# The first hop's table in a GNN kernel: x copied memory to memory by ScalarE, table stores on two queues, fewer free slots for dense rounds

## The chip, the cores and the metric

One core of one Trainium2 chip runs the kernel. The metric is the device time of one execution in microseconds (us). Engines are named as in the profile: PE is TensorE, DVE VectorE, ACT ScalarE, POOL GpSimd, SP the sync engine; SPq and ACTq are the issues of DMAs on the queues of SP and ScalarE.

## What is computed

Four graph layers over N = 100,000 nodes of 64 features and E = 50,000 edges (src, dst), dst sorted:

```python
edge_index = jnp.stack([src, dst])
x = _layernorm(x + _L0_gnn_ref(x, edge_index, edge_weight, ...))
x = _layernorm(x + _L1_gnn_ref(x, edge_index, ...))
x = _layernorm(x + _L2_gnn_ref(x, edge_index, edge_weight1, ...))
x = _layernorm(x + _L3_gnn_ref(x, edge_index, ...))
```

The change lies in the first layer, whose convolution has five hops, `h[col] = sum(norm * h[row])`, with a norm from the degree of both ends: `norm = dis[row] * edge_weight * dis[col]`.

## The kernel before, in words

Edges lie as 128 partitions of T = 391, one edge per partition and column; eight columns make a group, and there are NG = 49 groups. A hop gathers, for each column, 128 rows by an indirect DMA of POOL (line 725), so one group is eight gathers. VectorE multiplies by the norm (L755) and adds rows of the same destination (L769, L779), and SP stores the sums of the group (L1487).

Most nodes are no destination. For them the whole result needs only their own features. That is the dense work: 98 blocks of 1,024 nodes, in three lanes of one block each; a round of a lane has 57 steps, one step being one operation of one engine (transposes L437 and copy L447 first), and lane l starts 19 steps behind lane l - 1. All engines walk the same list of steps, by `steps.to(n)`, which issues every step below n. The first 17 rounds of each lane (1,007 = 17 x 57 + 2 x 19 steps) are spread evenly over slots: FREE slots ahead of the first hop and 49 for each of the four hops, so `early(slot) = (slot + 1)/SLOTS x 1,007` with SLOTS = 196 + FREE. With FREE = 24 VectorE, ScalarE and TensorE pass step 109.9 before slot 0 of the first hop. SP walks them too: it loads dense_in (L590) and stores results (L463), each behind a wait for the step.

The stage ahead of the first hop does these things:

- POOL gathers x at each edge's destination (`xc_gpsimd`) into six ring buffers, and SP stores each group into xc (L1482). POOL waits for the store of group g - 6 before it gathers group g.
- DVE, PE and ACT work out degrees and a table for every node, its place and its norm factor. The edges' four planes go to HBM and come back turned (`planes_scalar`, L1089 and L1094). Then come 31 rounds of matmuls (L1137), whose products ScalarE moves in 16 table moves (L1166, in `table_scalar`).
- The first hop gathers from x66, rows of 66 numbers: place, factor and the 64 features. SP writes the features: x_in loads a block of x into SBUF beside two constant columns (L1461), x_out stores whole rows of 264 bytes (L1468). Three buffers take turns; four blocks are passed ahead of each store to xc. When all are written, ScalarE stores the table over the first two columns, 98 stores of 1,024 pieces of 8 bytes (`table_store`, L1246).
- Weights: SP loads them (L213, `weights_sync`); ScalarE copies some products to where they are used (`weights_spread`, L263 to L269, behind chain 11, and `weights_spread_linear`, L276, lpair, behind chain 63). VectorE waits for both before its last step, and `weights_ready` lets PE and ACT begin dense rounds.
- POOL waits for all table stores and all xc stores before it gathers for the first hop.

SP's loop over the groups before, with the dense steps beginning behind group 26's store:

```python
for g in range(NG):
    for b in range(4 * g, min(DB, 4 * g + 4)):
        if b + 2 < DB:
            x_in(b + 2)
        x_out(b)
    i = g % RING
    e.wait_ge(*xc_got[i](16 * K8 * (g // RING + 1)))
    e.dma_start(columns(xc, g), flat(ring[i])...)
    steps.to(early(g - (NG - FREE) - 1))
```

Of the kernel before, what the change touches and what calls it, by code (L numbers as in the profile page):

```python
# [6 lines left out]
I32 = mybir.dt.int32  # L7
# [3 lines left out]
N = 100000  # L11
# [8 lines left out]
K8 = 8  # L20
# [85 lines left out]
def bass_gnn_resnorm(nc, x, src, dst, edge_weight, edge_weight1, W0, b0, W1, b1, W_sl, b_sl, W_sr, Wg_l, bg_l,  # L106
# [477 lines left out]
    def node_rows(b):  # L584

        return b * BLOCK, min(P, (N - b * BLOCK) // K8)
# [358 lines left out]
    def main():  # L945
        with ExitStack() as ctx:
# [8 lines left out]
            xs = [a[:].rearrange("p k s d -> p (k s d)")[:, 0:K8 * XW].rearrange("p (k d) -> p k d", d=XW) for a in both]  # L955
# [62 lines left out]
            xs_in = [sem(f"x_in{i}", 16 * len(range(i, DB, 3))) for i in range(3)]  # L1018
            xs_out = [sem(f"x_out{i}", 16 * len(range(i, DB, 3))) for i in range(3)]
# [23 lines left out]
            FREE = 24  # L1043
# [42 lines left out]
            def planes_scalar(e):  # L1086
                e.wait_ge(*iv(V["rounded"]))
                for v in range(4):
                    e.dma_start(plane_rows[v:v + 1, :].rearrange("a (p t) -> p (a t)", t=T), planes[v][:, 0:T]  # L1089
                                ).then_inc(planes_out.handle, 16)  # L1090
                e.wait_ge(*planes_out(64))
                for c in range(4):
                    n = tiles_in(c)
                    e.dma_start(tile_rows[0:n, :, c, :], plane_rows.rearrange("v (i e) -> i v e", e=P)[c * P:c * P + n, :, :]  # L1094
                                ).then_inc(planes_in.handle, 16)

# [56 lines left out]
            def table_scalar(e):  # L1153
                for m in range(NCH):
                    for c, q in rounds_at(m):
                        sums_copy(e, 4 * c + q)
                    if m % 2 == 0 and m < NCH - 1:
                        continue
                    b = m // 2
                    c, n = b // 4, (m % 2 + 1) * PER  # L1160
                    e.wait_ge(*told(m + 1))
                    if c >= 2 and b % 4 == 0:
                        e.wait_ge(*turned_o(4 * (c - 1)))
                    bank = PS[5 + b % 2][:, 0:n * 2 * K8].rearrange("p (s k) -> p k s", k=2 * K8)
                    for q in range(4):
                        o = e.copy(sums_of(c, q)[:, :, b % 4 * 32:b % 4 * 32 + n], bank[:, 4 * q:4 * q + 4, :])  # L1166
                    o.then_inc(moved_o.handle, 1)
                for n in range(12, 16):
                    sums_copy(e, n)
# [70 lines left out]
            def table_store(e):  # L1240
                e.wait_ge(*tv(6))
                for i in range(3):
                    e.wait_ge(*xs_out[i](16 * len(range(i, DB, 3))))
                for b in range(DB):
                    at, n = node_rows(b)
                    e.dma_start(x66_rows[at:at + n * K8, 0:2].rearrange("(p k) v -> p k v", k=K8), table[0:n, b, :, :]  # L1246
                                ).then_inc(table_put.handle, 16)
# [165 lines left out]
            with nc.Block() as block:  # L1413
                @block.gpsimd
                def _(e):
# [7 lines left out]
                    e.wait_ge(*table_put(16 * DB))  # L1423
                    for i in range(RING):
                        e.wait_ge(*xc_put[i](16 * in_slots(RING, lambda g: 1)[i]))
# [10 lines left out]
                def _(e):  # L1436
# [18 lines left out]
                    weights_sync(e)  # L1455

                    def x_in(b):
                        i = b % 3
                        at, n = node_rows(b)
                        e.wait_ge(*xs_out[i](16 * (b // 3)))  # L1460
                        e.dma_start(xs[i][0:n, :, 2:XW], x[at:at + n * K8, :].rearrange("(p k) d -> p k d", k=K8)  # L1461
                                    ).then_inc(xs_in[i].handle, 16)

                    def x_out(b):
                        i = b % 3
                        at, n = node_rows(b)
                        e.wait_ge(*xs_in[i](16 * (b // 3 + 1)))
                        e.dma_start(x66_rows[at:at + n * K8, :].rearrange("(p k) d -> p k d", k=K8), xs[i][0:n, :, :]  # L1468
                                    ).then_inc(xs_out[i].handle, 16)


                    steps = early_steps(dense_sync, e)
                    x_in(0)
                    x_in(1)
                    for g in range(NG):
                        for b in range(4 * g, min(DB, 4 * g + 4)):
                            if b + 2 < DB:
                                x_in(b + 2)
                            x_out(b)
                        i = g % RING  # L1480
                        e.wait_ge(*xc_got[i](16 * K8 * (g // RING + 1)))
# [123 lines left out]
                def _(e):  # L1605
                    e.wait_ge(*iv(V["kept"]))
                    e.activation(r_[:, 0:T], r_[:, 0:T], ACT.Sqrt).then_inc(ia.handle, 1)
                    e.preload_act_table_set("natural_log_exp_and_others")
                    planes_scalar(e)
                    table_scalar(e)  # L1610
                    weights_spread(e)
                    table_store(e)
                    weights_spread_linear(e)
# [26 lines left out]
                def _(e):  # L1640
# [7 lines left out]
                    for i in range(3):  # L1648
                        e.memset(xs[i][:, :, 0].bitcast(I32), ABSENT)
                        e.memset(xs[i][:, :, 1], 0.0)  # L1650
# [929 lines left out]
```

## Time and profile before

| | us |
|---|---|
| runs | 11,555.10, 11,603.72, 11,606.37 |
| median | 11,603.72 |
| profiled execution | 11,593.01 |
| its span, first to last instruction | 11,591.3 |
| PE busy in the span | 6,323.2 (55%) |
| DVE busy | 5,651.1 (49%) |
| ACT busy | 3,196.8 (28%) |
| POOL busy | 6,445.2 (56%) |

The first hop's first gather is 879 us after the start; before it lies the stage that the change rewrites. POOL is busy with the indirect DMAs alone, and a busy share is the mean over stages with different limits, so the stage has to be read from its own stretch: from waits, from windows (the share of the DMA engines and the GB/s stand last in a row of a window), and from the timelines of single engines, in which a row gives start, duration and instruction, and in brackets the idle time before it and what ended it.

### The profile page before, as it was taken

What the parts mean: (1) busy time and instruction counts of PE and PEld (TensorE: products, weight loads), DVE (VectorE), ACT (ScalarE), POOL (GpSimd) and SP (SyncE); (2) the same over time, 40 slices, a digit from 0 to 9 for tenths busy, and PEclk for the clock granted to TensorE, in tenths of its full rate; (3) what the DMA queues carried; (4) which work ended last, traced back from release to release, by engine and by line L of the source; (5) the groups of instructions that cost most, each with busy time, mean ns of one, the idle gap of its engine ahead of it and who ended that gap; (6) DMA issues with size and microseconds to landing.
All of it is one profiled execution on the core that took longest, in us unless ns stands there. A gap on an engine that the chain in (4) does not pass through costs nothing. (4 is left out here: it accounts for less than half of the span.)

```text
span 11591.3 us, 83526 instructions
## 1 busy us (share of the span) xinstructions
PE 6323.2 (55%) x21491; PEld 3260.4 (28%) x21491; DVE 5651.1 (49%) x16304; ACT 3196.8 (28%) x5481; POOL 6445.2 (56%) x6270
## 2 busy tenths in 40 slices
PE   6434545455456875545454520089676895630377
PEld 5312222222223432222222210033222552310254
DVE  3114545455453545546454566633345883430565
ACT  0022323233232322323232310034333662210143
POOL 4446656565655546566565667566463005657455
PEclk7566767677677986767676755589898996765698
DMA  4742322222225752222222222222232552222343
GB/s 117 133 56 79 91 73 85 65 80 84 72 80 151 214 164 75 85 68 84 70 78 73 86 77 65 65 54 59 49 64 56 168 163 51 64 55 51 85 128 102
DMA packets 1103191, 1018.50 MB, mean 88 GB/s; under 512 B 670469, under 2 KB 726163, under 8 KB 1090167
## 3 DMA queue, kind: packets, MB, share of 16 engines
q1 hardware_dynamic: 797158, 880.41, 24.1%
q0 software_dynamic: 200352, 130.16, 6.4%
q10 hardware_dynamic: 105201, 2.58, 1.4%
q8 instruction: 172, 2.82, 0.1%
q14 instruction: 308, 2.52, 0.1%
HBM read 492.47 MB, written 597.47 MB: 94 GB/s over the span
## 5 line engine op out<-in xcount | busy, mean ns | idle before, releaser
L725 POOL DMA_INDIRECT gathered<-hop,place_of_source x1564 | 1592.4, 1018 | 1085.8 <-issue 478.8
L725 POOL DMA_INDIRECT gathered<-u,place_of_source x1564 | 1632.9, 1044 | 927.8 <-issue 464.4
L779 DVE SCALAR_TENSOR_TENSOR first_node_sum<-sums,ends_first,first_node_sum 128x64 f32<-128x64 f32 x4290 | 1196.8, 279 | 99.9 <-remote 50.1
L725 POOL DMA_INDIRECT gathered<-x,row_of_source x782 | 811.5, 1038 | 545.4 <-issue 228.8
L769 DVE SCALAR_TENSOR_TENSOR sums<-sums,same_as_before,weighted 128x64 f32<-128x64 f32 x3510 | 979.8, 279 | 129.7 <-remote 33.7
L494 PE MATMUL bank<-dense_tmp,mean 128*128 128x512 f32 x980 | 600.8, 729 | 321.6 <-remote 101.0
L725 POOL DMA_INDIRECT gathered<-in_x_dram,dst_index x392 | 396.7, 1012 | 444.4 <-DMA xc<-gathered 327.6
L2461 POOL DMA_INDIRECT out_dram<-lane_out,node_to_write x392 | 391.4, 999 | 378.7 <-ACT lane_out L2380 273.0
L725 POOL DMA_INDIRECT pair<-h_sage,row_of_source x391 | 405.1, 1036 | 316.1 <-issue 137.5
L725 POOL DMA_INDIRECT gathered<-y,place_of_source x391 | 405.3, 1037 | 285.1 <-issue 116.5
L494 PE MATMUL bank<-dense_a,bd_gmean 128*128 128x512 f32 x196 | 188.1, 1060 | 687.3 <-DVE dense_out L487 489.0
L494 PE MATMUL bank<-dense_a,center 128*128 128x512 f32 x588 | 465.4, 886 | 163.9 <-issue 87.6
L725 POOL DMA_INDIRECT gathered<-x_with_place,src_index x391 | 403.4, 1032 | 224.9 <-issue 114.8
L725 POOL DMA_INDIRECT source_row<-x,row_of_source x391 | 402.0, 1028 | 190.8 <-issue 125.7
L486 DVE COPY dense_out<-bank 128x512 f32<-128x512 f32 x196 | 134.8, 688 | 658.6 <-remote 645.0
L455 DVE COPY dense_out<-bank 128x512 f32<-128x512 f32 x294 | 198.3, 686 | 506.1 <-remote 425.1
L505 ACT ACTIVATE dense_tmp<-bank,eps_col 128x512 f32<-128x512 f32 x490 | 330.1, 687 | 371.4 <-remote 215.3
L755 DVE TENSOR_TENSOR weighted<-gathered,bank 128x512 f32<-128x512 f32 (+1 forms) x490 | 332.7, 679 | 204.6 <-DMA gathered<-u,place_of_source 86.7
L725 POOL DMA_INDIRECT first_sum<-head_sums,row_of_first_end x2 | 2.3, 1161 | 728.1 <-DMA head_sums<-head_sums 727.8
L494 PEld LDWEIGHTS bank<-dense_tmp,mean 128*128 128x128 f32 x980 | 206.1, 230 | 686.6 <-issue 274.5
L2503 DVE SCALAR_TENSOR_TENSOR head_sums<-head_sums,same_as_before 128x256 f32<-128x256 f32 x780 | 377.8, 484 | 24.6
L1318 PE MATMUL bank<-w1cat,hidden 128*128 128x384 f32 x784 | 319.9, 555 | 89.0 <-ACT conv_out L1349 66.5
(512 smaller groups left out, 15786.0 us busy)
## 6 DMA issues: line engine op xcount, KB each, us to landing
head_sums<-head_sums SPq DMA_DIRECT2D x98, 1024.0 KB
y<-conv_out SPq DMA_DIRECT2D x294, 256.0 KB
conv_out<-y SPq DMA_DIRECT2D x245, 256.0 KB
hop<-sums SPq DMA_DIRECT2D x196, 256.0 KB
turned<-rows_turned SPq DMA_DIRECT2D x196, 256.0 KB
cat<-turned SPq DMA_DIRECT2D x196, 256.0 KB
u<-conv_out SPq DMA_DIRECT2D x196, 256.0 KB
lane_raw<-x SPq DMA_DIRECT2D x196, 256.0 KB
```

The source lines that it names most:

```text
L455: e.tensor_copy(W.out[b][l][:, :], W.bank[l][0][:, :]).then_inc(W.chain[l].handle, 1)
L486: e.tensor_copy(to[:, :, 0:D], W.bank[l][0][:, :].rearrange("p (k d) -> p k d", d=D))
L494: m = e.matmul(W.bank[l][b][:, :], w, W.b(v, l), start=i == 0, stop=i == len(pairs) - 1)
L505: m = e.activation(W.b(o, l), src_ap, func, bias=v[:, 0:1], scale=scale)
L725: return e.indirect_dma_start(out=into, out_offset=None, in_=tab, in_offset=bass.IndirectOffsetOnAxis(ap=index, axis=0), bounds_check=top, ...
L755: e.tensor_tensor(weighted[g % 2][:, 0:n, :], st.rows_of(g), over(st.weight[:, cols], D), ALU.mult).then_inc(st.weighed.handle, 1)
L769: e.scalar_tensor_tensor(s[:, k, :], b, go[:, t:t + 1], m[:, k, :], ALU.mult, ALU.add).then_inc(st.summed.handle, 1)
L779: e.scalar_tensor_tensor(h, row_, flast[:, t:t + 1], h, ALU.mult, ALU.add).then_inc(st.headed.handle, 1)
L1318: e.matmul(PS[Y_BANKS[y % 3]][:, 0:K6 * D], hid[2 * (g % 2) + k % 2][:, (k // 2) * P:(k // 2 + 1) * P], wts["w1cat"][:].rearrange("p k m - ...
L2461: e.indirect_dma_start(out=out, out_offset=bass.IndirectOffsetOnAxis(ap=scat[:, t:t + 1], axis=0), in_=W.out[0][0][:, k * D:(k + 1) * D], ...
L2503: e.scalar_tensor_tensor(s[:, k, :], b, go[:, t:t + 1], s[:, k, :], ALU.mult, ALU.add).then_inc(summed.handle, 1)
```

## The change

- The passes over x on SP (x_in, x_out) go, with their buffers and constant columns. `x_copy` takes their place: 16 DMAs from x to x66 in memory, each of 6,250 rows of 64 numbers into rows of 66. ScalarE issues one behind each of its 16 table moves. POOL waits for all 16 before the first hop.
- `table_store` takes a range and no longer waits for the rows of x. ScalarE stores blocks 0 to 49, SP the others, three ahead of each xc store from group 29 on.
- The weight loads go from SP to ScalarE, ahead of its first activation; the edge planes from ScalarE to SP; both spreads from ScalarE to SP, ahead of the xc stores of groups 28 and 33.
- FREE goes from 24 to 16, so SP's dense steps begin behind group 34's store, SLOTS is 212 instead of 220, and step 76.0 must be passed before slot 0 of the first hop.

```diff
-            xs_in = [sem(f"x_in{i}", 16 * len(range(i, DB, 3))) for i in range(3)]
-            xs_out = [sem(f"x_out{i}", 16 * len(range(i, DB, 3))) for i in range(3)]
+            COPIES, ON_SCALAR, PER_GROUP = 16, 50, 3
+            SPREAD, LINEAR, STORE = 28, 33, 29
+            x_copied = sem("x_copied", 16 * COPIES)
...
-            FREE = 24
+            FREE = 16
...
-            def planes_scalar(e):
+            def planes_sync(e):
...
+            def x_copy(e, i):
+                a, b = i * N // COPIES, (i + 1) * N // COPIES
+                e.dma_start(x66_rows[a:b, 2:XW], x[a:b, :]).then_inc(x_copied.handle, 16)
...
                     o.then_inc(moved_o.handle, 1)
+                    x_copy(e, b)
...
-            def table_store(e):
+            def table_store(e, lo, hi):
                 e.wait_ge(*tv(6))
-                for i in range(3):
-                    e.wait_ge(*xs_out[i](16 * len(range(i, DB, 3))))
-                for b in range(DB):
+                for b in range(lo, hi):
...
                     e.wait_ge(*table_put(16 * DB))
+                    e.wait_ge(*x_copied(16 * COPIES))
...
-                    weights_sync(e)
...
+                    planes_sync(e)
 
                     steps = early_steps(dense_sync, e)
-                    x_in(0)
-                    x_in(1)
                     for g in range(NG):
-                        for b in range(4 * g, min(DB, 4 * g + 4)):
-                            if b + 2 < DB:
-                                x_in(b + 2)
-                            x_out(b)
                         i = g % RING
+                        if g == SPREAD:
+                            weights_spread(e)
+                        elif g == LINEAR:
+                            weights_spread_linear(e)
+                        if g >= STORE:
+                            at = ON_SCALAR + (g - STORE) * PER_GROUP
+                            table_store(e, at, min(DB, at + PER_GROUP))
...
                 def _(e):
+                    e.wait_ge(*iv(V["cleared"]))
+                    weights_sync(e)
                     e.wait_ge(*iv(V["kept"]))
                     e.activation(r_[:, 0:T], r_[:, 0:T], ACT.Sqrt).then_inc(ia.handle, 1)
                     e.preload_act_table_set("natural_log_exp_and_others")
-                    planes_scalar(e)
                     table_scalar(e)
-                    weights_spread(e)
-                    table_store(e)
-                    weights_spread_linear(e)
+                    table_store(e, 0, ON_SCALAR)
                     weights_ready(e)
```

On ScalarE, from behind the last full table moves to the first dense copy, the order before is:

```order
L1151 COPY sums_1<-bank 112x512 x4
L263 DMA g3pair<-scr 64x4
L264 DMA g3pair<-scr 64x4
L265 DMA bd_l_1<-s_m_1 64x64
L266 DMA v_bl_1<-scr 64x1
L269 DMA g_stack<-scr 64x64 x4
...
L1246 DMA x_with_place<-conv_out_1 1024x1x2 x97
L1246 DMA x_with_place<-conv_out_1 672x1x2
L276 DMA lpair<-s_lin 64x8 x2
L447 COPY dense_xT_1<-bank 128x512
```

and with the change, from the last but one table move:

```order
L1099 DMA x_with_place<-in_x_dram 6250x64
L1155 COPY sums_1<-bank 128x512
L1170 COPY dense_xT_1<-bank 128x4x16
L1170 COPY dense_yT_1<-bank 128x4x16
L1170 COPY dense_a_1<-bank 128x4x16
L1170 COPY dense_b_1<-bank 128x4x16
L1099 DMA x_with_place<-in_x_dram 6250x64
L1155 COPY sums_1<-bank 112x512 x4
L1249 DMA x_with_place<-conv_out_1 1024x1x2 x50
L447 COPY dense_xT_1<-bank 128x512
```

The spreads and 48 of the 98 table stores have left ScalarE, and a copy of 6,250 rows stands behind each table move.

On SP, from group 25's store to xc on, before (xc_gathered names the ring buffer; 463 and 590 are dense steps):

```order
L1482 DMA xc<-gathered_1 128x512 [waits xc_gathered1]
L1482 DMA xc<-gathered_1 128x512 [waits xc_gathered2]
L590 DMA dense_in_1<-in_x_dram 128x512
L590 DMA dense_in_1<-in_x_dram 128x512 [waits dense0_chain0]
L1482 DMA xc<-gathered_1 128x512 [waits xc_gathered3]
L1482 DMA xc<-gathered_1 128x512 [waits xc_gathered4]
L1482 DMA xc<-gathered_1 128x512 [waits xc_gathered5]
L463 DMA x<-dense_out_1 128x512 [waits dense0_chain0]
```

and with the change, from group 33's linear spread on:

```order
L276 DMA lpair<-s_lin 64x8 [waits chain]
L276 DMA lpair<-s_lin 64x8
L1249 DMA x_with_place<-conv_out_1 1024x1x2 [waits index_vector]
L1249 DMA x_with_place<-conv_out_1 1024x1x2 x2
L1472 DMA xc<-gathered_1 128x512 [waits xc_gathered3]
L1249 DMA x_with_place<-conv_out_1 1024x1x2 [waits index_vector]
L1249 DMA x_with_place<-conv_out_1 1024x1x2 x2
L1472 DMA xc<-gathered_1 128x512 [waits xc_gathered4]
L590 DMA dense_in_1<-in_x_dram 128x512
L590 DMA dense_in_1<-in_x_dram 128x512 [waits dense0_chain0]
L1249 DMA x_with_place<-conv_out_1 1024x1x2 [waits index_vector]
```

SP's first dense wait has moved from behind group 26's store to behind group 34's; ahead of it stand the spreads and table stores. The dense store of step 58 (lane 1) and its like stand before the xc store of group 48.

## Rows read from the trace of the kernel before

**Rows 1.** Waits of POOL to 880 us: engine, line, releaser; total us, times, longest.

```profile
POOL gathered L725 <- DMA xc<-gathered: 353.0, 28, 107.3
```

**Rows 2.** Timeline of POOL: start, duration, line; in brackets idle time before, and releaser.

```profile
18.61 1.18 POOL L725 DMA_INDIRECT gathered<-in_x_dram,dst_index  x1 [5.88 <-DMA dst_index<-in_dst_dram]
...
122.38 1.00 POOL L725 DMA_INDIRECT gathered<-in_x_dram,dst_index  x1 [39.13 <-DMA xc<-gathered]
123.68 1.00 POOL L725 DMA_INDIRECT gathered<-in_x_dram,dst_index  x1 [0.30 <-issue]
...
879.15 1.49 POOL L725 DMA_INDIRECT gathered<-x_with_place,src_index  x1 [25.36 <-DMA xc<-gathered]
```

**Rows 3.** Windows: x passes, a load of x, table stores, first hop, a later stage.

```profile
core 0: us, PE busy (x) PEld busy (x) DVE busy (x) ACT busy (x) POOL busy (x), PEclk, DMA share, GB/s
97.00:511.00 414.00, 303.42 (x1344) 280.56 (x1344) 123.22 (x217) 21.55 (x80) 183.98 (x184) 0.55 0.57 159
114.00:116.00 2.00, 2.00 (x3) 0.69 (x3) 0.00 (x0) 0.00 (x0) 0.00 (x0) 1.00 0.71 182
...
540.00:650.00 110.00, 0.00 (x0) 0.00 (x0) 0.00 (x0) 0.00 (x0) 10.53 (x11) 0.50 1.22 10
879.00:1482.00 603.00, 298.97 (x944) 150.37 (x944) 295.06 (x1014) 178.29 (x299) 403.33 (x391) 0.71 0.31 85
4904.00:5503.00 599.00, 305.98 (x792) 139.67 (x792) 315.22 (x988) 161.40 (x263) 406.35 (x391) 0.70 0.25 76
```

**Rows 4.** Timeline of SP: 127-row load and next issue; weight loads; dense rounds.

```profile
10.38 0.47 SPq L1443 DMA_DIRECT2D src_index<-in_src_dram  x1
10.89 7.14 SPq L1444 DMA_DIRECT2D src_index<-in_src_dram  x1
...
36.37 0.58 SPq L213 DMA_DIRECT2D bd_sl<-in_L_gnn_W_sl_dram  x1
...
96.32 0.60 SPq L213 DMA_DIRECT2D b_row<-in_L_gnn_b_dram  x1
...
513.01 144.43 SPq L590 DMA_DIRECT2D dense_in<-in_x_dram  x2
...
786.99 0.33 SPq L590 DMA_DIRECT2D dense_in<-in_x_dram  x1
```

**Rows 5.** Timeline of ACT: first and fifteenth table move, spread, table stores, dense rounds.

```profile
151.55 0.77 ACT L1166 COPY rows_turned<-bank 128x128 f32<-128x128 f32 x4 [56.86 <-PE bank L1137]
...
372.82 0.27 ACT L1166 COPY dense_xT<-bank 128x128 f32<-128x128 f32 x1 [14.59 <-PE bank L1137]
...
406.87 0.53 ACTq L263 DMA_DIRECT2D g3pair<-scr  x1
...
513.91 136.87 ACTq L1246 DMA_DIRECT2D x_with_place<-conv_out  x98
...
657.18 0.59 ACT L447 COPY dense_xT<-bank 128x512 f32<-128x512 f32 x1 [262.25 <-PE bank L437]
...
846.62 0.59 ACT L447 COPY dense_xT<-bank 128x512 f32<-128x512 f32 x1 [4.95 <-remote]
```

**Rows 6.** Timeline of DVE: table made, weights before and after spreads, hop's first product.

```profile
398.52 0.98 DVE L1237 SCALAR_TENSOR_TENSOR conv_out<-conv_out,cat 128x784 int32<-128x784 f32 x1
...
420.48 0.58 DVE L349 TENSOR_REDUCE t_m<-t_gl 128x64 f32<-128x256 f32 x1 [13.63 <-DMA g_stack<-scr]
...
449.78 0.16 DVE L380 TENSOR_SCALAR s_lin<-bank 64x8 f32<-64x8 f32 x1 [1.96 <-issue]
...
892.57 0.67 DVE L755 TENSOR_TENSOR weighted<-gathered,bank 128x512 f32<-128x512 f32 x1
```

**Rows 7.** All waits, 510 to 880 us: the one that holds the weights.

```profile
DVE t_v L390 <- DMA lpair<-s_lin: 205.1, 1, 205.1
```

**Rows 8.** Waits of DVE in the first hop, 892 to 1523 us.

```profile
DVE dense_out L486 <- remote: 103.5, 15, 14.8
...
DVE bank L751 <- DMA gathered<-x_with_place,src_index: 5.8, 2, 3.7
```

More of the change, by code:

```diff
@@ L953, in main @@
             top_sums = [a[:, :, 1, :] for a in both]
-            xs = [a[:].rearrange("p k s d -> p (k s d)")[:, 0:K8 * XW].rearrange("p (k d) -> p k d", d=XW) for a in both]
             cat = [sb(ctx, f"cat{i}", [P, 2, 2, 512]) for i in range(2)]
@@ L1454, in _ @@
                     e.dma_start(tbefore[0:7, 3:4], col(dst[3 * P * P - 1:390 * P:P])).then_inc(tile_in.handle, 16)
-                    weights_sync(e)
[L1457 to L1469, printed above, removed]
+                    planes_sync(e)
                     steps = early_steps(dense_sync, e)
-                    x_in(0)
-                    x_in(1)
                     for g in range(NG):
-                        for b in range(4 * g, min(DB, 4 * g + 4)):
-                            if b + 2 < DB:
-                                x_in(b + 2)
-                            x_out(b)
                         i = g % RING
+                        if g == SPREAD:
[5 more added lines that the diff above has]
+                            table_store(e, at, min(DB, at + PER_GROUP))
                         e.wait_ge(*xc_got[i](16 * K8 * (g // RING + 1)))
@@ L1647, in _ @@
                         e.memset(ring[i][:], 0.0)
-                    for i in range(3):
-                        e.memset(xs[i][:, :, 0].bitcast(I32), ABSENT)
-                        e.memset(xs[i][:, :, 1], 0.0)
                     e.memset(go[:], 0.0)
```

## Prediction, blind

> **What bounds the kernel now.** I read the waits of POOL first, since POOL issues every gather and the first hop cannot start before its last one of this stage. In the first 880 us POOL waits 353 us, in 28 pieces, until a store to xc has freed one of its six gather buffers; one piece is 107 us long [rows 1]. Its timeline gives the length: 392 gathers from 18.61, the first one of the hop at 879.15, and 1.30 us from one gather to the next where nothing holds it (1.00 of work and 0.30 of issue), so 392 gathers need 511 us and not 860 [rows 2].
>
> Then the windows, for what SP does meanwhile: 97 to 511 us holds the two passes over x (98 blocks, 4.22 us each), and four blocks lie ahead of each store to xc, so a group takes 16.9 us on SP against 10.4 on POOL [rows 3]. In SP's own timeline one row of 144 us follows, an issue of dense_in inside which SP waits for the first dense round [rows 4]. Why that round is late stands on ScalarE and VectorE. The table is complete at 399.5, but ScalarE stores it only from 513.91, because table_store waits for the last x_out; it takes 136.87 us; only behind it does ScalarE issue lpair, and its first dense copy is at 657.18 [rows 5]. VectorE had s_lin ready at 449.9 [rows 6], and then waits 205 us for lpair to land [rows 7]. So two chains hold this stage: SP's x passes until 511, and x passes, table stores, last weights, dense rounds after that. VectorE begins the hop at 892.57 [rows 6]; 110 steps of dense rounds must lie behind it there.
>
> **The change, part by part.**
> 1. The x passes leave SP. Xc stores follow POOL. The gain in POOL's waits is counted in the sum below, by when the hop can start, and not twice.
> 2. ScalarE issues the 16 copies instead, one behind each table move. Moves 1 to 15 are (372.82 - 151.55)/14 = 15.8 us apart [rows 5]; a copy that is shorter hides behind TensorE's rounds. No row has a copy from HBM to HBM. Nearest below: while one block of x is loaded in the same 256-byte pieces, 182 GB/s move [rows 3]; 1.6 MB at that rate is 8.8 us. Nearest above: load and store of x one behind the other, 4.22 us for 1,024 rows [rows 3], so 25.8 us for 6,250. A load of 127 rows (194 KB) blocks the queue's next issue for 7.14 us, 27 GB/s, about a sixteenth of what the others show [rows 4], so the row count decides over how many DMA engines a transfer goes. I take 14 us, ten sixteenths of 182 GB/s, since 6,250 splits evenly into ten and not into sixteen parts. Then the table is not delayed: 0 us, hidden by TensorE; with that cover gone each microsecond above 15.8 costs 15 us, since 15 copies have a move behind them.
>    The Trainium skill (DMA: Bandwidth & Descriptors, "Why a DMA increments its semaphore by 16 and not by 1") gives the largest count up to 16 that divides both slowest dimensions: 10 here. The same page ("Specifications") says that writes below 512 B become read-modify-writes; no row has a 256-byte write, and by that rule the copy would lie nearer the 25.8 us. That is rival A.
> 3. Weight loads go from SP to ScalarE (on SP they run from 36.37 to 96.92 [rows 4], 60 us), ahead of ScalarE's square root. ScalarE has nothing else until then, and begins them some 20 us earlier than SP could. I cost it at nothing; if they run 10 us over, the whole table chain is 10 us later. The edge planes go to SP, which has nothing else: nothing, and SP's first xc store comes behind them, with no x passes in front, so POOL resumes at 122.38 [rows 2] at the latest.
> 4. SP's 16 spread issues stand ahead of xc store 28 and wait for VectorE's chain, which ScalarE met at 406.87 [rows 5]; the last of them had landed by 420.48 [rows 6]. POOL, at 122.38 + 28 x 10.43 = 414 at the latest, needs that store for group 34. So it goes on at about 421, and gathers 34 to 48 end at 421 + 15 x 10.43 = 577 if dense work lets SP store. lpair waits for s_lin, 449.9 [rows 6], and POOL needs xc store 33 only at 473: nothing.
> 5. Table stores need tv(6), 399.5 [rows 6], and no x_out. One costs 136.87/98 = 1.40 us [rows 5], with the DMA share over 1 [rows 3], so two queues share this rate. ScalarE issues 50; SP issues 27 (groups 29 to 37) before its next dense wait. 77 x 1.40 = 108, so ScalarE is free for dense work at 399.5 + 108 = 507. Were each queue free to run at 1.40, it would be 470.
> 6. The dense rounds. Before hop slot 0 VectorE must pass step 24/220 x 1,007 = 109.9 before and 16/212 x 1,007 = 76.0 now. ScalarE's dense copies show steps 1 and 77 at 657.18 and 846.62 [rows 5]: 76 steps are 189 us, so some 187 to pass 76. First product of the hop: 507 + 187 = 694 instead of 892.6, **199 us earlier**. SP's xc store 48 stands behind step 58, which came 130 us after the first dense copy (786.99 - 657.18) [rows 4, 5]: 637, so the hop's first group is gathered by 652, hidden by 42 us.
> 7. 33.9 steps move from the free stretch into four hops, 4.75 instead of 4.58 per slot. In the first hop VectorE is idle 603 - 295 = 308 us [rows 3], and its longest wait is for dense work (103.5 us) while gathers hold it 5.8 us [rows 8]. 49 x 4.58 = 224 steps, so 1.37 us of idle per step: 33.9 x 1.37 = **46 us later**. Bounds: 0, since a later stage with 4.85 steps per slot takes 599 us, no more than the hop's 603 [rows 3]; and 603/224 = 2.7 us per step, 91 us.
>
> Sum: -199 + 46 = -153 us. The profiled execution took 11,593 us, 11 us under the median of the three runs. Predicted: 11,593 - 153 = **11,440 us**.
>
> **Rivals.**
> A, the other side. The copies outrun their cover. ScalarE's queue takes the next copy only when the last one has left it, as the blocked issue behind the 127-row load shows [rows 4]; ScalarE's next table move stands behind the copy; TensorE waits for the moves. Decisive point: at 15.8 + 153/15 = 26 us per copy the gain is gone. At 32 us it is 15 x 16.2 = 243 us late against 153 gained: 11,683. For it: pieces of 256 B written to rows of 264. Against it: 26 us is already what load plus store took with a full wait between them.
> B, the pace. The steps moved into the hops cost their full 2.7 us and ScalarE starts late: 91 instead of 46, and 30 us more of stores and dense rounds that run beside SP's table stores: 11,593 - 199 + 91 + 30 = 11,515. For it: no gather holds VectorE in the hop. Against it: the 599 us of the later stage.
> C, the change does not do what it says: SP stays bound. SP waits for dense steps 37 and 58 inside the stage as before (step 58 let it go at 786.99 [rows 4]), POOL's buffers stay full, and the start of the hop is held by xc stores. With 4.75 steps per group and POOL ahead I see this hidden; if dense work comes 60 us late the gain is 95: 11,500.
> D, better than summed: stores from two queues do not slow each other (470 instead of 507) and the moved steps are free: 153 + 37 + 46 = 236, 11,357.
>
> **How the numbers follow.** My forecast has 0.60 (gain 95 to 215). D has 0.12, B and C 0.12 together, A 0.16, half of it beyond no change. The range leaves out A's far side and the last of D: 11,350 to 11,550; its lower end is D's sum, its upper end a copy of 22 us (11,440 + 15 x 6.2 = 11,533) or B. A measurement of this kernel tells about 0.5%, 58 us, from no change. A gain over 58 us: forecast and D, B and C nearly whole, a little of A: 0.82. Within: 0.10. Slower by more: 0.08.
>
> **What would show it.** Sixteen copies some 16 us apart on ScalarE's queue, and the table complete near 399.5. POOL's waits for xc stores down from 353 us to 60 or less, longest below 40. Table stores from about 400, lpair near 452, first dense copy of ScalarE near 507. First gather of the hop near 640, first product near 694. Stretches from one hop's first gather to the next longer by about 11 us. Wrong would be: table moves more than 16 us apart (A); a first dense copy near 507 with a first product beyond 740, or POOL still waiting over 100 us for xc after 510 (C); hops longer by over 20 us each (B).

## The result, and the profile after

The change makes the kernel slower: 11,710 us (median of 10 runs) beside 11,602 us before, a ratio of 1.010 (95% interval 1.008 to 1.012), where I had forecast 11,440. The profiled execution took 11,711 us. The experiments below ran in other sessions, in which before took 11,371 to 11,407 us and the change again 1.012 (1.009 to 1.015) of it; so runs are compared by their ratio to before in their own session. Dates in traces differ between sessions too: of the same changed kernel, the table is complete at 682.9 us in one and at 663.9 in another, and the hop's first gather comes at 929.7 and at 900.2. A difference of some 30 us between dates of two sessions tells nothing by itself.

The windows of after give the place. Their columns are those of [rows 3].

```profile
core 0: us, PE busy (x) PEld busy (x) DVE busy (x) ACT busy (x) POOL busy (x), PEclk, DMA share, GB/s
144.00:400.00 256.00, 17.28 (x94) 26.77 (x93) 8.64 (x12) 0.77 (x4) 196.01 (x198) 0.50 0.25 52
...
427.00:664.00 237.00, 212.28 (x988) 210.47 (x988) 84.28 (x116) 18.33 (x72) 0.00 (x0) 0.50 0.90 93
930.00:1540.00 610.00, 312.23 (x981) 156.06 (x980) 303.73 (x1038) 187.20 (x312) 401.62 (x391) 0.72 0.31 87
```

From 144 to 400 us TensorE does 94 matmuls. In the same stretch of before it does 1,159, and the granted clock is 0.50, 1.2 GHz, in both (this row is of before):

```profile
144.00:400.00 256.00, 247.36 (x1159) 245.16 (x1159) 97.48 (x137) 21.55 (x80) 120.67 (x122) 0.50 0.56 157
```

What differs is POOL: 198 gathers against 122. TensorE's timeline of after shows how the slow stretch begins.

```profile
138.73 5.28 PE L1141 MATMUL bank<-conv_out,cat 128*128 128x16 f32 x24
145.05 0.19 PE L1141 MATMUL bank<-conv_out,cat 128*128 128x16 f32 x1 [1.04 <-issue]
147.85 0.18 PE L1141 MATMUL bank<-conv_out,cat 128*128 128x16 f32 x1 [2.62 <-issue]
...
404.77 0.19 PE L1141 MATMUL bank<-conv_out,cat 128*128 128x16 f32 x1 [2.61 <-issue]
```

Up to 144 us, 24 matmuls take 5.28 us. After that each takes its 0.19 us, and mostly 2.6 us pass ahead of it, put down to "issue": TensorE waits for nothing that the profile shows. The weight load in between does the same, so TensorE starts one instruction per 1.40 us (176 of the 187 steps between two starts from 145 to 404 us are 1.40). I call this **the crawl**. VectorE's and ScalarE's single instructions take what they took before; they only get nothing to do. POOL's timeline gives the other side.

```profile
113.10 1.00 POOL L725 DMA_INDIRECT gathered<-in_x_dram,dst_index  x1 [30.42 <-DMA xc<-gathered]
...
403.69 1.00 POOL L725 DMA_INDIRECT gathered<-in_x_dram,dst_index  x1 [0.30 <-issue]
706.10 0.99 POOL L725 DMA_INDIRECT gathered<-in_x_dram,dst_index  x1 [301.41 <-DMA xc<-gathered]
...
929.72 0.99 POOL L725 DMA_INDIRECT gathered<-x_with_place,src_index  x1 [19.74 <-DMA xc<-gathered]
```

POOL resumes at 113.10 and issues 224 gathers 1.30 us apart without a break until 404.7. The crawl starts some 30 us into that run and ends about 20 us behind it: TensorE is back at its full rate at 427. Then POOL stands still for 301 us, because SP's spreads ahead of xc store 28 wait for the late table. Its waits to 880 us are nearly those of before in sum (359.8 against 353.0), with 301 in one piece (columns as in [rows 1]):

```profile
POOL gathered L725 <- DMA xc<-gathered: 359.8, 4, 301.4
```

ScalarE's timeline answers to [rows 5].

```profile
277.39 0.27 ACT L1170 COPY rows_turned<-bank 128x128 f32<-128x128 f32 x1 [178.74 <-remote]
...
427.25 0.27 ACT L1170 COPY rows_turned<-bank 128x128 f32<-128x128 f32 x1 [149.09 <-remote]
...
450.89 10.61 ACTq L1099 DMA_DIRECT2D x_with_place<-in_x_dram  x1
...
461.55 0.59 ACT L1155 COPY sums<-bank 128x512 f32<-128x512 f32 x1 [9.89 <-issue]
...
682.93 94.10 ACTq L1249 DMA_DIRECT2D x_with_place<-conv_out  x50
792.28 0.59 ACT L447 COPY dense_xT<-bank 128x512 f32<-128x512 f32 x1 [113.94 <-PE bank L437]
```

The first table move comes at 277 and not 152, the second 150 us later. VectorE's timeline has the table complete, lpair landed, and the hop's first product, as [rows 6] and [rows 7].

```profile
681.92 0.98 DVE L1242 SCALAR_TENSOR_TENSOR conv_out<-conv_out,cat 128x784 int32<-128x784 f32 x1
...
775.64 0.06 DVE L390 MEMSET t_v<- 128x1 f32 x1 [7.27 <-DMA lpair<-s_lin]
...
948.95 0.17 DVE L751 TENSOR_TENSOR bank<-w_times_dis,gathered 128x8 f32<-128x8 f32 x1
```

The table is complete at 682.9 us where it was 399.5, 283 us late, and the first product stands 57 us behind that of before. (The row is of the norm; the product of L755 follows 0.2 us behind it in both kernels.) From the hop's first gather to the first of the stage behind the four hops it is 2,694 us (929.7 to 3,624) against 2,611 (879.2 to 3,490), 83 us more. So the profiled execution is 51 us late at the hop's first gather and 134 behind the four hops; 16 of that come back later, which leaves 118 between the two profiled executions.

### The profile page after: what moved, and what is told of

It reads as the page before. It is cut to its first block and busy times, and to the rows that moved or that the text cites. A ratio compares the mean times of both kernels' runs of the same rounds, so it can differ in the third digit from the quotient of the medians.

```text
span 11709.5 us, 83344 instructions
## 1 busy us (share of the span) xinstructions
PE 6247.3 (53%) x21491; PEld 3235.2 (28%) x21491; DVE 5644.0 (48%) x16298; ACT 3200.8 (27%) x5481; POOL 6454.5 (55%) x6270
## 5 line engine op out<-in xcount | busy, mean ns | idle before, releaser
L486 DVE COPY dense_out<-bank 128x512 f32<-128x512 f32 x196 | 134.5, 686 | 663.8 <-remote 601.9
L755 DVE TENSOR_TENSOR weighted<-gathered,bank 128x512 f32<-128x512 f32 (+1 forms) x490 | 332.5, 678 | 197.5 <-DMA gathered<-u,place_of_source 80.9
L659 DVE SCALAR_TENSOR_TENSOR dense_a<-dense_a 128x512 f32<-128x512 f32 x98 | 67.9, 693 | 708.2 <-issue 367.0
L2313 PE MATMUL bank<-ident,heads 128*128 128x128 f32 x1568 | 362.6, 278 | 8.2 <-DVE heads L2496 4.7
```

What stands on the lines that cost most here:

```text
L486: e.tensor_copy(to[:, :, 0:D], W.bank[l][0][:, :].rearrange("p (k d) -> p k d", d=D))
L755: e.tensor_tensor(weighted[g % 2][:, 0:n, :], st.rows_of(g), over(st.weight[:, cols], D), ALU.mult).then_inc(st.weighed.handle, 1)
L2313: e.matmul(to, o[:, at_], ident[:], start=True, stop=False, is_transpose=True)
```

## The experiments

Theories: **T**, POOL's unbroken gathers slow TensorE. **Q**, the moved queues or the copies slow it, whatever POOL does. **C**, the copies hold the table moves (my rival A). **P**, the pace is dear in the hops (my rival B).

**e1_paced.** POOL held by the table moves.

```diff
                     e.wait_ge(*xc_put[i](16 * (g // RING)))
+                    if 10 <= g < 26:
+                        e.wait_ge(*moved_o(g - 9))
+                    elif g == 26:
+                        e.wait_ge(*tv(6))
```

> After, with GpSimd's gather groups 10 to 25 each held until one more table move of ScalarE is done, so that between 144 and 400 us it pauses some 5 us in each 16 us, as it did before the change. Theory T (gathers issued without a pause slow TensorE to one matmul per 2.8 us): TensorE's table rounds run at full rate, the table is complete at 400 to 430 us and not near 690, gathers of this stage end near 700, and the time is 150 to 250 us under after (11,460 to 11,560). Theory Q (it is the moved queues or the ScalarE copies, whatever GpSimd does): one matmul per 2.8 us from 144 us on all the same, 11,700. Theory C (the copies of 17 us hold the table moves): moves 17 to 18 us apart in both, so T plus 20 to 30 us.

Measured: 0.991 of before (0.988 to 0.995). The window of e1_paced:

```profile
144.00:400.00 256.00, 234.42 (x1096) 233.53 (x1096) 92.70 (x128) 19.10 (x76) 126.31 (x127) 0.50 0.88 122
```

The crawl is gone though copies and queues are those of after, and the table is complete at 428.7. T holds; Q falls.

**e2_drain.** A wait for the group before, in the first stage.

```diff
+                    if g >= RING:
+                        e.wait_ge(*xc_got[(g - 1) % RING](16 * K8 * ((g - 1) // RING + 1)))
```

> After, with each gather group of this stage held until the group before it has landed: a pause of 2 to 4 us after every 8 gathers. If TensorE is slowed by what GpSimd has issued and not landed, or by stretches of over some 15 us without a pause, this short pause is enough: table rounds at full rate, table complete at 400 to 440 us, time near 11,550. If it is the mean rate of gathers, TensorE still crawls or runs at a part of its rate: table complete at 550 or later, time within 60 us of after.

Measured: 0.997 (0.995 to 0.998); 1,092 matmuls in the window, table complete at 415.6. The crawl is gone. But only the first pauses are short, 1.8 to 2.9 us; from 159 us on, beside the copies, a group takes longer to land, and most pauses are 6 to 9 us, as long as those of before. So this run does not say how short a pause may be. POOL's group takes 12 to 19 us, so SP reaches the spreads at 487 only.

**e3_copy_on_sync.** The copies on SP, ahead of xc stores 0 to 15.

```diff
-                    x_copy(e, b)
...
+                        if g < COPIES:
+                            x_copy(e, g)
```

> After, with the 16 copies issued by SyncE, one ahead of each of its first 16 xc stores, and none by ScalarE. A copy occupies its queue for some 17 us, so SyncE frees a gather buffer each 17 us and GpSimd pauses by itself until about 380 us. Theory T: TensorE at full rate, moves 15.8 us apart, table complete at 395 to 405; time 11,450 to 11,550. Against e1_paced this shows what the copies cost on ScalarE: 20 to 30 us by theory C, nothing if they hide. Theory Q with the queues at fault: TensorE crawls, 11,700.

Measured: 0.997 (0.995 to 0.999); 1,169 matmuls, table complete at 394.0. Beside e2 the table is 21.6 us earlier, so the copies on ScalarE cost its chain about 20 us: from the first to the fifteenth move it is 228.3 us in e2 and 221.3 here (as in before), and behind the fifteenth another 14 are lost, where ScalarE waits 15.8 us for the queue to take the last copy, as its timeline of e2_drain shows:

```profile
383.44 16.25 ACTq L1101 DMA_DIRECT2D x_with_place<-in_x_dram  x1
...
399.78 0.58 ACT L1157 COPY sums<-bank 112x512 f32<-112x512 f32 x1 [15.80 <-issue]
```

C is true, and small. From 380 us on POOL is unbroken again here, and TensorE falls back in the chain of weights: a step of it (L301 and L303) comes each 2.0 us at 479 us and mostly each 8.4 us from 498 on, and the first dense copy is at 599.

**e4_before_free16.** Before, with `FREE = 16`.

> Before, with only the pace of the dense rounds changed from 24 to 16 free slots: 34 steps move from ahead of the first hop into four hops. My forecast's terms: first product of the hop some 84 us earlier (34 steps of 2.5 us) if the steps bind there, and 46 us back in the hops (0 to 91): 11,555, between 11,515 and 11,605. Rival P (the pace is dear in the hops, 80 us and more, as the four longer hops of after suggest): 11,600 or more, each hop 8 to 36 us longer.

Measured: 0.9995 (0.997 to 1.002). The 38 us that I had expected (0.997) lie just outside the interval. The first product comes at 775 instead of 893, and the four hops take 2,656 us and not 2,611, but these are dates of two sessions. The pace by itself moves time and gains none that this run can show. Nor do the 45 us confirm my 46: in eleven runs whose hops are those of the change (after, after_again, e1, e2, e3, e5, e6, e9, e11, e12, e14) the four hops take 2,622 to 2,694 us, 2,664 in the mean.

**after_again**, the change once more beside the next three.

> After, unchanged, as the measure for the runs beside it: 0.8 to 1.2% above before, the stretch of one TensorE instruction per 1.40 us from about 144 to 425 us as in its first trace.

Measured: 1.012 (1.009 to 1.015), 95 matmuls in the window, table complete at 663.9.

**e5_thin.** 16 floats a row and not 64, and from other rows, so this kernel does not compute the result; it has the same number of gathers.

```diff
-                        gather(e, x, dsti[:, t:t + 1], flat(ring[i])[:, k * D:(k + 1) * D], last_row)
+                        gather(e, x.rearrange('n (a d) -> (n a) d', d=16), dsti[:, t:t + 1], flat(ring[i])[:, k * D:k * D + 16], last_row)
```

> After, where the 392 gathers of this stage fetch 16 floats a row and not 64 (and from other rows, so xc holds other numbers; the same 128 descriptors each, the same 1.30 us apart, a quarter of the bytes). If the issuing of descriptors without a pause is what slows TensorE (theory T): the crawl stays, one instruction per 1.40 us, and the time is within 30 us of after. If it is the gathered bytes, or the queue filling up with unfinished transfers: no crawl, table complete near 400, 150 to 250 us under after.

Measured: 1.011 (1.008 to 1.014). The window of e5_thin, at 31 GB/s where after had 52:

```profile
144.00:400.00 256.00, 17.11 (x92) 26.33 (x92) 8.64 (x12) 0.77 (x4) 185.61 (x187) 0.50 0.17 31
```

The crawl does not hang on the bytes.

**e6_drain3.** e2's wait where `g % 3 == 0` only.

> After, with a wait for the landed gathers before every third group only: stretches of 24 gathers (31 us) and then a pause. If the crawl needs some 30 us of unbroken gathers to begin, it is there for a few us at the end of each stretch, and the table is complete between 400 and 460; if it begins after some 15 us (as in runs of 16 gathers in the hops), TensorE crawls for half of the time, and the table is complete at 480 or later.

Measured: 1.007 (1.003 to 1.010), table complete at 602. The window of e6_drain3:

```profile
144.00:400.00 256.00, 88.68 (x401) 93.38 (x401) 34.50 (x48) 5.81 (x26) 173.32 (x174) 0.50 0.45 74
```

174 gathers, and a third of the matmuls. Neither number that I named (400 to 460, or half) holds: the second to the sixth stretch have the crawl nearly throughout, so a pause of 1.9 us behind 31 us does not end it; one of 10 us (with one gather in it) ahead of 320 us does, and TensorE is at its full rate for some 20 us.

**e7_drain_all.** e2's wait in stage_gpsimd as well: `e.wait_ge(*st.gathered_of(g - 1))`.

> After, with the wait for the group before to have landed in every stage (hops, top, and the later ones), not in the first alone. By theory T TensorE crawls in every stage in which GpSimd gathers on without a pause, so the dense rounds go faster in the hops: hops of 570 to 600 us and not 610, and 50 to 200 us under the run with the wait in the first stage alone. The rival: in the hops GpSimd's own rate binds, each pause of 2 us in a group of 12.3 us is lost, 49 groups x 2 us = 100 us per stage, and the time is above after.

Measured: 0.988 (0.985 to 0.991). Of the two rivals neither came alone. From first to last gather the first hop is longer (645 us, 609 in e2), as the rival says, but the next one begins 12 us behind it and not 47. The four hops take 2,610 us, 2,644 in e2, a difference inside the spread named at e4.

**e8_early_spread.** e7 with `SPREAD, LINEAR, STORE = 24, 28, 25`.

> The run with the waits in every stage, and with SyncE's last weights ahead of xc store 24 and 28 and its table stores from group 25 (they were 28, 33, 29). In the run with waits those stood behind xc store 27, which a paced GpSimd reaches at 487 us, 75 us after the table is complete (412). If that order holds the first dense round (564 to 579 us there, 507 in my forecast), the first dense copy comes at 500 to 530 and the hop's first gather 30 to 60 us earlier: 11,190 to 11,230 where that run would take 11,256. If not: no difference.

Measured: 0.993 (0.990 to 0.995), a miss: first dense copy at 576 where e7 had 564, and no faster (0.988 there, the intervals just meet). What else holds it I did not settle.

**e9_busy_pause.** No wait for a transfer; POOL does four iotas into a spare tile behind each 8 gathers of the first stage.

```diff
+                    if g >= RING:
+                        for n in range(4 * (g - RING), 4 * (g - RING) + 4):
+                            if n:
+                                e.wait_ge(*spared(n))
+                            e.iota(spare[:], pattern=[[1, C]], base=0, channel_multiplier=C).then_inc(spared.handle, 1)
```

> After, where GpSimd does four small iotas (0.45 us each, about 2.5 us with their waits) behind each 8 gathers of the first stage, and waits for no transfer. If TensorE only needs GpSimd to stop issuing gathers for a moment, no crawl, and the table is complete at 400 to 430 as with the wait for landed gathers. If it needs the queue empty (all gathers landed), the crawl stays wholly or in part: complete at 500 to 664.

Measured: **0.987** (0.984 to 0.990). POOL's timeline and the window of e9_busy_pause (POOL's count holds the iotas; some 168 are gathers):

```profile
134.62 1.00 POOL L725 DMA_INDIRECT gathered<-in_x_dram,dst_index  x1 [0.31 <-issue]
135.63 2.04 POOL L1072 IOTA spare<- 128x392 int32 x4
137.82 1.01 POOL L725 DMA_INDIRECT gathered<-in_x_dram,dst_index  x1 [0.15 <-POOL spare L1072]
```

```profile
144.00:400.00 256.00, 233.50 (x1089) 231.69 (x1089) 90.29 (x124) 19.09 (x76) 204.02 (x251) 0.50 0.93 133
```

The gathers are nearly as many as in e6 (174), and TensorE has its full rate: what counts is how they are broken up, and not how many there are. Nor need they have landed. Counted from the packets of the gathers' queue (32 to a gather), one to three gathers are still under way at the end of each pause from 162 to 400 us, and in after, where TensorE crawls, mostly one. Table complete 423.1, first dense copy 527.7, hop's first gather 649, first product 660.2. What holds the hop's start now is POOL: VectorE has done its dense steps and waits for the first gather, as its waits of e9_busy_pause show:

```profile
DVE bank L751 <- DMA gathered<-x_with_place,src_index: 23.3, 1, 23.3
```

**e10_before_drain_all.** Before, with e7's waits.

> Before, with the wait for the group before to have landed in every stage. In the first stage before already pauses 6 to 8 us in each group, so nothing changes there; in the later stages TensorE's gaps beside runs of 16 gathers go. The same step took after from e2 (waits in the first stage) to 94 us less, so 11,300 to 11,330 where before takes 11,402; if this gain hangs on the change, 11,400.

Measured: 0.996 (0.995 to 0.998), less than the 0.991 to 0.994 expected. Beside e15 (0.950, pauses that wait for no landing) a pause that waits for the gathers to land seems to take back most of what it gives; no run separates the two.

**e11_met_wait.** As e2, with `g - 3` for `g - 1`.

> After, with a wait in the first stage for the gathers three groups back, which have landed long before (a gather lands 2 to 3 us after its issue): one more waiting instruction a group and no pause. If the pause is what helps: as after, the crawl from 144 to 425 us, 1.2% over before. If the waiting instruction itself is enough: as with the wait for the group before, 0.3% under before.

Measured: 1.013 (1.010 to 1.016), 97 matmuls in the window. The pause helps, and not the instruction.

**e12_short_pause.** One iota for four.

> As the run with four iotas, with one iota of 0.5 us behind each 8 gathers of the first stage. If any break in GpSimd's issuing is enough: table complete near 420, hop's first gather near 620, 1.3% under before. If the pause must have a length between 0.7 and 2.2 us: TensorE crawls from about 144 us, and the time is 0.5 to 1.2% over before.

Measured: 1.010 (1.006 to 1.015), 117 matmuls in the window; POOL's timeline of e12_short_pause has the break:

```profile
132.52 1.00 POOL L725 DMA_INDIRECT gathered<-in_x_dram,dst_index  x1 [0.30 <-issue]
133.53 0.47 POOL L1072 IOTA spare<- 128x392 int32 x1
134.17 1.01 POOL L725 DMA_INDIRECT gathered<-in_x_dram,dst_index  x1 [0.16 <-POOL spare L1072]
```

134.17 less 132.52 is 1.65 where 1.30 is usual, so only 0.35 us are added, and that is too little. In e9 it is 1.90 (137.82 less 134.62, less 1.30).

**e14_pause_16.** Four iotas behind every second group.

> As the run with four iotas, but behind every second group only: 16 gathers (21 us), then 2.2 us. With 24 gathers and a wait of 2 us TensorE crawled for about half of the table stage. If 21 us of gathers are short enough: table complete near 420, 1.3% under before, and the first stage 25 to 45 us shorter for GpSimd. If not: a part of the crawl, table complete at 450 to 550, 0.99 to 1.005 of before.

Measured: 0.997 (0.995 to 1.000), 691 matmuls, table complete at 522. Sixteen in a row is already too many for a pause of 2 us.

**e13_pause_all.** e9, and in stage_gpsimd two iotas (1 us) ahead of each group of every later stage that POOL gathers for in this block.

> As the run with four iotas, with two more iotas (1 us) behind each 8 gathers of all later stages. If TensorE is held back there by unbroken gathers: each hop and later stage 10 to 20 us shorter from first gather to first gather, and 50 to 150 us under e9 (11,100 to 11,200 on that chip; 0.973 to 0.982 of before). If GpSimd's rate binds there: 49 groups of 1 us longer each stage, 0.99 to 1.02 of before.

Measured: **0.937** (0.933 to 0.940), 10,666 us, far below what I expected: between the profiled executions of e9 and e13 the four hops are 351 us shorter, some 88 each and not 10 to 20, and all that lies behind them 257. The second hop in the windows of e9_busy_pause and, behind it, of e13_pause_all:

```profile
1314.00:1981.00 667.00, 345.64 (x1080) 176.63 (x1080) 325.01 (x1066) 206.57 (x343) 397.94 (x391) 0.71 0.23 75
```

```profile
1234.00:1814.00 580.00, 353.84 (x1080) 176.55 (x1080) 326.17 (x1066) 204.83 (x341) 450.15 (x489) 0.77 0.26 86
```

The same 1,080 matmuls in 580 us instead of 667. TensorE's gaps over 5 us, counted from the trace, fall from 19 with 215 us to 18 with 107, the longest from 30 to 7 us. No engine's own work got shorter: PE is busy 354 us and not 346, DVE and ACT are within 1%, though the granted clock is higher (0.77 against 0.71). So the gain is in the gaps. And VectorE now waits for what it should wait for, gathers, as its waits of e13_pause_all show:

```profile
DVE weighted L757 <- DMA gathered<-hop,place_of_source: 195.7, 42, 12.7
```

In e9 that wait is 18.6 us in the same stretch. Each group costs POOL about 1 us more, and from one hop's first gather to the next it is 580 us and not 667.

**e15_before_pause_all** and **e16_pause_all_short**: two iotas everywhere, on before and on after.

> Before, with two iotas (1 us) behind each 8 gathers in the first and all later stages. The pauses in the later stages were worth 5% on the changed kernel, so by theory T 0.945 to 0.955 of before here; the first stage of before is bound by its x passes and gains nothing. What is left between this run and e16 is then what the change itself is worth without the crawl: 150 us by my forecast. If the changed pace of the dense rounds was a part of the 5%: this run stays above 0.97.

> After, with two iotas (1 us) behind each 8 gathers in the first stage too, and not four. If 1 us is enough there: table complete near 420, hop's first gather 20 to 40 us earlier than with four, 0.933 to 0.937 of before. If 1 us is too short: the crawl in the first stage, table complete past 600, 0.95 to 0.96.

Measured: 0.950 (0.946 to 0.954) and 0.949 (0.945 to 0.953). So the 5% belongs to the pauses and not to the change. In e16 1 us in the first stage is too short (448 matmuls in the window, table complete at 578), and the change gains nothing over e15; with 2 us there (e13) it stands at 0.937/0.950 = 0.986 of e15, each by its own session's before, or 10,666 against 10,811 us. These are two sessions, with four iotas a group in e13's first stage and two in e15's.

## Why the prediction was wrong

**What failed is one assumption, used in steps 1 and 2:** that a stage runs on at its rate when another engine's rate rises. I wrote that the table is complete at 399.5, "hidden by TensorE", because only ScalarE's moves seemed able to delay it, and I counted POOL's freedom only as a gain. The x passes on SP had held POOL to a group per 16.9 us, with a pause of 6 to 8 us in each; that was what kept TensorE at its rate. The change takes the pauses away, TensorE crawls, and the table is 283 us late. e9 adds 1.9 us of pause behind each 8 gathers and changes nothing else: 0.987, which is 151 us off the 11,593 us of the profiled execution (121 to 182 by the interval, 0.9843 to 0.9896), where I had forecast 153.

That 151 stands so near 153 is in part luck. The terms missed on both sides: in e9 the table is complete 24 us later than I had, the dense rounds ahead of the hop take 110 us and not 187, the first product stands at 660 and not 694, and the four hops take 2,673 us, 62 more than before's and not 46 (dates of two sessions).

The clue stood in the trace of before, in the first hop. Its window and TensorE's timeline there:

```profile
936.00:964.00 28.00, 0.68 (x2) 0.00 (x0) 1.23 (x3) 3.15 (x6) 21.62 (x22) 0.60 0.16 27
```

```profile
935.65 1.02 PE L494 MATMUL bank<-dense_b,w 128*128 128x512 f32 x2
964.12 0.61 PE L473 MATMUL bank<-g3pair,dense_yT 128*128 128x16 f32 x2 [27.44 <-issue]
```

TensorE stands still for 27 us with no releaser, and the only engine that works is POOL, with 22 gathers in a row. I read [rows 8] and saw VectorE wait for "remote" there, and priced it as the pace of the dense rounds.

By steps:
1. **x passes leave SP.** Right as to POOL: it resumed at 113.1 (122.4 at the latest). What that does to TensorE was missing.
2. **Copies.** I took 14 us for one and no delay. While 15 of them moved, the row 427 to 664 has 93 GB/s, so 1.6 MB take 17.2 us; the steady moves are mostly 17.2 to 17.4 us apart in e9 against 16.1 in before and e3, and the table is 20 to 30 us late (415.6 in e2, 423.1 in e9, 394.0 in e3), not 0: the term is off by that, far from the 153 us at which rival A decides. My ten sixteenths are not shown by it. They rested on 27 GB/s as a sixteenth of "what the others show", 432 GB/s, and no row shows more than 182. The copies have half the rate of a load in the same pieces (182 GB/s, [rows 3]). The Trainium skill (DMA: Bandwidth & Descriptors, "Specifications") has writes under 512 B become read-modify-writes; the load's pieces are below 512 B too, so the rule as it stands does not tell the two rates apart, and no run here isolates it.
3. **Weights to ScalarE, planes to SP.** Nothing, as forecast: the planes were in, and the first table rounds began at 134.1.
4. **Spreads ahead of xc store 28.** The mechanism was right, the date was not: it waits for the table, so POOL stood until 706 and not 421. Where POOL is paced by waits (e2), SP comes to the spreads only at 487, some 70 us behind the table.
5. **Table stores.** Right, in e9, where SP's 27 ran beside ScalarE's 50 as I had it: 104.5 us for the 77, and I had 108.

```profile
423.12 104.46 ACTq L1255 DMA_DIRECT2D x_with_place<-conv_out  x50
```

   In e2 ScalarE's 50 ran alone and took 67.8 us. Both are 1.36 us a store, so two queues do share one rate, and rival D's first half falls. In after SP, held by POOL and by lpair, put only 17 beside the 50: 94.1 us.
6. **Dense rounds.** From the first dense copy to the first product 157 us in after (792.3 to 949.0) and 133 in e9 (527.7 to 660.2); I had 187. So in e9 the product is at 660, earlier than my 694, though the dense rounds began 21 us later than my 507. The order of the two paths was wrong too: ScalarE's copy of step 77 stands at 637.9 in e9, 110 us behind the first, and from 637 VectorE waits 23 us for POOL's gather, which I had "hidden by 42 us".
7. **Pace in the hops.** 46 forecast (0 to 91 given). Over before's 2,611 the four hops are 83 us longer in after, 45 in e4, 53 in the mean of the eleven runs named at e4 and 11 to 83 in single ones. So the size is right as far as single traces tell, and they tell neither 46 from rival B's 91 nor what part is the crawl in the hops. With the pauses the four hops take 2,322 us in e13 and 2,314 in e15: then no cost of the pace shows.

So of the rivals A held a little, B was not told apart, and C's sign, POOL waiting over 100 us for xc, appeared as a result of the late table. Slower by over 58 us had 0.08, on A's account alone. None of them had the mechanism, and the forecast and all rivals took an engine's rate as its own.

**Not settled:** why TensorE starts only one instruction per 1.40 us there. The bytes are not it (e5), nor gathers that have not landed (e9), a lack of waiting instructions (e11), or the granted clock, 0.50 in crawl and full rate alike. Nor is it the transfer of instructions from memory, as far as the trace records it. From 144 to 400 us the trace of after has two packets of 8 KB of instructions, 0.4 us each, and none of 16 KB, of which before has eight in the same stretch; so but for 0.8 us nothing of that kind was under way while TensorE stood still between its starts:

```profile
q14 instruction: 2, 0.02, 0.0%
```

Whether TensorE and POOL's issuing of gathers share some other path was not tried. In the later stages no row shows the 1.40 us steps for long, only gaps; that the same cause is behind both rests on e13 and e15, where the same pauses close them.

## What to carry to other kernels

When a change frees an engine, ask what its faster rate does to its neighbours, and look for "issue" gaps that have no releaser and see who is busy in them. A stall that a change removes may have been what let another engine run. Where GpSimd issues gathers back to back beside TensorE's work, break them up: 8 gathers and then 1 to 2 us of something else (iotas here; in the first stage 0.85 us was too short and 1.9 was enough). With two iotas (0.85 us) in all later stages that took 5% off the kernel before and, by 0.937 against 1.012, 7% off the changed one.

## What the runs showed of the hardware that I had not expected

- Indirect gathers 1.30 us apart for 30 us or more (e14: for 21 us, in part) brought TensorE from a matmul per 0.22 us (24 in 5.28) to one per 2.80, with bytes between 31 and 52 GB/s. It recovered some 20 us behind the end of 224 in a row, and behind 24 within a pause of 10 us (e6).
- Matmuls in the same 256 us by the pause added to POOL's stream: 0.35 us behind 8 gathers, 117; 1.9 us behind 24, mostly, 401; 0.85 us behind 8, 448; 1.9 us behind 16, 691; 1.9 us behind 8, 1,089; mostly 3 to 9 us behind 8 (before, e1, e2, e3), 1,092 to 1,169. After itself had 94.
- Copies from HBM to HBM in pieces of 256 B run at 93 GB/s, and from the third on hold their queue's next issue for 6 to 12 us, the last for 16 to 17.
- Table stores of 1,024 pieces of 8 bytes took 1.36 us each, from one queue (50 in 67.8 us, e2) or two (77 in 104.5 us, e9).
